# A banded cross-attention and gated FFN block on 8 cores: another order of loads, queues and TensorE steps

## The chip, the cores and the metric

The kernel runs on the 8 cores of one Trainium2 chip. Each core takes 2 of the 16 batches and no core talks to another. The metric is the device time of the slowest core in microseconds (us), as the median over runs. Timed runs carry no profile; the rows below come from one profiled execution.

## The reference, cut to what matters

```python
def layernorm(x): return (x - mean(x)) / sqrt(var(x) + 1e-5)      # over the last axis

# x, ctx: (16, 256, 256) f32; 16 heads of 16
q = layernorm(x); k = v = ctx
scores = einsum('bhqd,bhkd->bhqk', qh, kh) * 0.25
scores = where(abs(i - j) > 64, -inf, scores)
y = einsum('bhqk,bhkd->bhqd', softmax(scores), vh)
x = x + y @ W_proj.T + b_proj
z = layernorm(x)
h = silu(z @ wg.T) * (z @ wu.T)                                    # 256 -> 768
x = x + h @ wd.T                                                   # weights are int32 / 127
```

## The kernel before

Every engine has a program written out by hand, with semaphores for each hand-over; the order of the lines is the order of the work. Per core there are B = 2 batches of 256 tokens (two tiles of 128, so NT = 4 tiles), and 16 heads per batch in groups of 4, so G = 8 groups over both batches, four for each.

**Front.** SP loads X (one DMA per batch), ACT loads the transposed context `ctxT`. DVE norms X (`stats`, `norm1`), TensorE transposes it (`x_turn`). Q and K are split into a high and a low f16 part: `k_high` and `q_high` on ACT, `k_low` on POOL (L279), `q_low` on DVE. DMAs then restack the parts in SBUF: `stack` (L223) writes 128 KB for each of four slots of `Q4` and `K4`, so that one matmul over 64 rows sums all products of high and low parts. Eight stacks serve a batch. Seven of batch 0 go through SP's queue and one through POOL's (L277); of batch 1 again seven and one (L282). POOL also fills the shift rows of `K4` with a memset of 64x2048 for each batch (L272). `operands(b)` is TensorE's wait for the stacks.

**Attention.** For group g TensorE computes scores with queries on the partitions only for their row maxima: `scores_inner` (two banks, bands of 192 keys) and `scores_outer` (one bank). Each begins with matmuls that add the mask: an identity of 64 rows against the 64x64 masks (L648, L628). DVE takes the maxima (`max_inner` 0.96 us, `max_outer` 0.69 us), TensorE turns them (`neg_turn`), ACT copies them (`neg_copy`, L330), and SP's DMA `shift(g)` (L229, 2 KB) writes them as a further row of `Q4`. Then `scoresT(g)` (L683) computes the scores again with keys on the partitions, already shifted, `exps` on ACT (L335) makes probabilities, POOL's `mask` (L299) zeroes what lies outside the band, two heads at a time, and `sum_heads` (L700) multiplies with the values, whose extra columns of ones give the sums; `heads_copy` takes the result out.

TensorE runs these as a software pipeline over steps k = 0 to 7: in step k the maxima of group k, `scoresT(k-2)` in two halves and `sum_heads(k-3)` (its first at k = 4, where two come). `warm_up` (L775) are matmuls without use, in numbers given by FILL: 8, 8 and 4 in the front, 3 and 2 in the steps 0 and 1. `scoresT` rotates over four banks, later two. The order of the waits in TensorE's program matters: in step 2 the whole of `scoresT(0)` stands behind `scores_outer(2)`.

**SP's queue** holds, in this order: X, the stacks of batch 0, `ctxs` (512 KB), the stacks of batch 1, `shift(0)`, the bias, `shift(1)`, the projection weights, the other shifts, the stores. POOL issues the FFN weights (cast from int32 to f16): gate and up once Q4 of batch 0 is there, down once `shift(0)` has landed.

**Second norm and FFN.** `heads_turn`, `divide`, `y_turn`, `yT_copy`, `project`, `residual1` follow for each tile. The inverse root of the second norm is 13 short DVE instructions for a batch (`root_guess`, `root_third`, `root_newton`, L453 to L462). `gate_up` (L752, 8 matmuls), `silu` (ACT), `hidden` (DVE), `hidden_high` (ACT), `hl` (POOL for batch 0, L306; DVE for batch 1) and `down` (L767) run over 13 units; ACT's table for Silu is loaded at the first `silu`. The projection of batch 1 (tiles 2 and 3) runs after `gate_up(0)`.

Of the kernel before, what the change touches and what calls it, by code (L numbers as in the profile page):

```python
# [15 lines left out]
P = 128  # L22
# [15 lines left out]

# [10 lines left out]
VW = 32  # L49

TWO_BANKS = (G - 3) * GROUP
# [3 lines left out]
FILL = (3, 2, 3, 8, 8, 4)  # L55

ROOT_END = 0.5 ** (1 / 3)
ROOT_START = (ROOT_END * 3 / 8) ** (1 / 5)
ROOT_OPS = 3 + 5 * QT

ROOT_GUESS = float(0x5F094000 + (1 << 30))

# [3 lines left out]

GU_BANK = [(0, 1, 2)[n % 3] if n < HT else (0, 1, 2, 5, 6)[(n - HT) % 5] for n in range(NU)]
# [6 lines left out]
def build_program():  # L74
# [23 lines left out]
    with es:  # L98
        psum = es.enter_context(nc.psum_tensor("psum", [P, 8, 512], F32))


# [4 lines left out]
        eps = sb("eps", [P, 1], F32)  # L106
        rstd1 = sb("rstd1", [P, NT], F32)
        xn1 = sb("xn1", [P, NT, D], F32)
        st2 = sb("st2", [P, NT, 6], F32)
        mv2 = sb("mv2", [P, NT, 2], F32)  # L110
        rstd2 = sb("rstd2", [P, NT], F32)
        negvar2 = sb("negvar2", [P, NT], F32)
        newton = sb("newton", [P, NT], F32)
        newton3 = sb("newton3", [P, NT], F32)
# [11 lines left out]
        ident = sb("ident", [P, P], F32)  # L126
        ident_twice = sb("ident_twice", [BLK, 2, BLK], BF16)
        masks = sb("masks", [BLK, 2, BLK], BF16)
        neg = sb("neg", [P, G, 2, GROUP], F32)
# [24 lines left out]
        s_ones_v, s_ones_k, s_vals = sem("vals_ones"), sem("k_rows_filled"), sem("vals_ready")  # L154
        s_zero_q = sem("q_rows_zeroed")
        s_eps = sem("eps_ready")
# [5 lines left out]
        s_q4_last, s_k4_last = sem("q_last_slot_stacked0"), sem("k_last_slot_stacked1")  # L162
# [9 lines left out]
        s_st2, s_mv2, s_rs2, s_xn2 = sem("stats2"), sem("mv2"), sem("rstd2"), sem("normed2")  # L172
# [6 lines left out]
        bank_a, bank_av, bank_in, bank_out = psum[:, 0, :], psum[:, 5, :], psum[:, 6, :], psum[:, 7, :]  # L179

        bank_neg = bank_av[0:GROUP, T:2 * T]

        def slot_rows(dst, slot, b):
            return dst[slot * DH:(slot + 1) * DH, b].rearrange("d (h u) t -> d h (u t)", u=DT)

# [3 lines left out]
        def bank_b(r):  # L189
            return psum[:, 1 + r // 2, (r % 2) * 3 * BLK:(r % 2 + 1) * 3 * BLK]  # L190

        def bank_st(n):
            banks = (3, 4, 6, 7) if n < TWO_BANKS else (3, 4) if n < TWO_BANKS + GROUP else (3, 4, 1, 2)
            return psum[:, banks[n % len(banks)], :]

        def bank_tile(i):

            return psum[:, (7, 6, 3, 4)[i], :]  # L200


        def bank_x2(b, u):
            return (bank_in, (bank_out, bank_av)[b])[u]
# [4 lines left out]
        def bank_down(i):  # L209

            return (bank_out[:, 0:D], bank_out[:, D:2 * D], psum[:, 3, 0:D], psum[:, 4, 0:D])[i]

        with nc.Block() as block:

            @block.sync
            def _(sp):
                for b in range(B):
                    sp.dma_start(X[:, b * QT:(b + 1) * QT, :], x_in[:, b * QT:(b + 1) * QT, :]).then_inc(ld_x[b], 16)

                def stack(dst, parts, b, part, slots, ready, done):  # L220
                    sp.wait_ge(ready, b + 1)
                    for slot in slots:
                        sp.dma_start(slot_rows(dst, slot, b), parts[:, part, b].rearrange("p u t -> p (u t)")).then_inc(done, 16)  # L223


                def shift(g):
# [4 lines left out]
                stack(K4, kparts, 0, 0, (0, 2), s_kh, s_k4[0])  # L231
                stack(K4, kparts, 0, 1, (1, 3), s_kl, s_k4[0])
                stack(Q4, qparts, 0, 0, (0, 1), s_qh, s_q4[0])
                stack(Q4, qparts, 0, 1, (2,), s_ql, s_q4[0])
                sp.dma_start(ctxs[:], ctx_in).then_inc(ld_v, 16)
                stack(K4, kparts, 1, 0, (0, 2), s_kh, s_k4[1])
                stack(K4, kparts, 1, 1, (1,), s_kl, s_k4[1])
                stack(Q4, qparts, 1, 0, (0, 1), s_qh, s_q4[1])
                stack(Q4, qparts, 1, 1, (2, 3), s_ql, s_q4[1])
                shift(0)  # L240
                sp.dma_start(bias[:], bias_in.partition_broadcast(P)).then_inc(ld_bias, 16)
                shift(1)
                sp.dma_start(wpT[:], wp_in).then_inc(ld_wp, 16)
                for g in range(2, G):
                    shift(g)
                for i in range(NT):
                    sp.wait_ge(s_yo, i + 1)
                    sp.dma_start(out[:, i, :], yo[:, i, :]).then_inc(s_o, 16)
                sp.wait_ge(s_o, 16 * NT)

            @block.gpsimd
            def _(pool):
# [8 lines left out]

                for m, (step, cm) in enumerate(((1, -1), (-1, 1))):
                    nc.gpsimd.affine_select(out=masks[:, m], in_=masks[:, m], compare_op=ALU.is_ge, fill=MASKED, base=0,  # L263
                                            pattern=[[step, BLK]], channel_multiplier=cm).then_inc(s_const, 1)

# [3 lines left out]

                pool.wait_ge(s_const, 4)  # L270
                for b in range(B):
                    nc.gpsimd.memset(K4[ROWS:P, b].bitcast(F32), SHIFT_TWICE).then_inc(s_ones_k, 1)  # L272
                    pool.wait_ge(s_ones_k, b + 1)

                    if b == 1:
                        pool.wait_ge(s_ql, 1)
                        pool.dma_start(slot_rows(Q4, SLOTS - 1, 0), qparts[:, 1, 0].rearrange("p u t -> p (u t)")).then_inc(s_q4_last, 16)  # L277
                    pool.wait_ge(s_kh, b + 1)
                    nc.gpsimd.tensor_tensor(kparts[:, 1, b], ctxT[:, b], kparts[:, 0, b], ALU.subtract).then_inc(s_kl, 1)  # L279
                    pool.wait_ge(s_kl, b + 1)  # L280
                    if b == 1:
                        pool.dma_start(slot_rows(K4, SLOTS - 1, 1), kparts[:, 1, 1].rearrange("p u t -> p (u t)")).then_inc(s_k4_last, 16)  # L282

                pool.wait_ge(s_q4[0], 16 * (SLOTS - 1))
                pool.wait_ge(s_q4_last, 16)
                weights(0, wgT, wg_in)
                weights(1, wuT, wu_in)

# [3 lines left out]

                def mask(g):
                    for n0 in range(GROUP * g, GROUP * (g + 1), 2):
                        pool.wait_ge(s_P, n0 + 2)
                        for lo, n, base, step, cm in ((0, WINDOW, WINDOW, 1, -1), (WINDOW, P, 0, -1, 1),
                                                      (BAND, P, 0, 1, -1), (BAND + P, WINDOW, 0, -1, 1)):
                            p = probs[:, n0:n0 + 2, lo:lo + n]
                            nc.gpsimd.affine_select(out=p, in_=p, compare_op=ALU.is_ge, fill=0.0, base=base,  # L299
                                                    pattern=[[0, 2], [step, n]], channel_multiplier=cm).then_inc(s_mk, 1)  # L300

                for g in range(G):
                    mask(g)
                for n in range(HT):
                    pool.wait_ge(s_hh, n + 1)
                    nc.gpsimd.tensor_tensor(hl[:, 0, n], hf[:, n % GU_BUF], hh[:, 0, n], ALU.subtract).then_inc(s_hl[0], 1)  # L306

            @block.scalar
            def _(act):
                for b in range(B):  # L310
                    act.dma_start(ctxT[:, b], ctxT_in[:, b]).then_inc(ld_ct[b], 16)

# [11 lines left out]
                def q_high(b):  # L324
                    act.wait_ge(s_xT, b + 1)
                    nc.scalar.activation(qparts[:, 0, b], bank_in.rearrange("p (u t) -> p u t", u=DT), ACT.Copy).then_inc(s_qh, 1)

                def neg_copy(g):
                    act.wait_ge(s_nT, g + 1)
                    nc.scalar.activation(negT[:, g, :], bank_neg, ACT.Copy, scale=1.0 / SHIFT).then_inc(s_nc, 1)  # L330
# [6 lines left out]
                def heads_copy(g):  # L337
                    act.wait_ge(s_av, g + 1)
                    nc.scalar.activation(heads[:, g], bank_av[:, 0:T], ACT.Copy).then_inc(s_ho, 1)
# [17 lines left out]
                def hidden_high(n):  # L357
# [6 lines left out]
                k_high(1)  # L364
                nc.scalar.activation(vals[:, :, :, DH:VW], eps[:].unsqueeze(2).unsqueeze(3).to_broadcast([P, NT, HEADS, VW - DH]), ACT.Copy,
                                     bias=1.0, scale=0.0).then_inc(s_ones_v, 1)
                q_high(0)
                root(1)

                act.wait_ge(s_warm, 1)  # L370
                nc.scalar.activation(warm[:], eps[:], ACT.Exp)
                q_high(1)
                first, second = range(0, GROUP // 2), range(GROUP // 2, GROUP)
                for k in range(G):
                    if k >= 2:
                        exps(k - 2, first)
                        if k == 2:
                            neg_copy(k)
                        if k == 4:
                            heads_copy(0)  # L380
                        exps(k - 2, second)
                    if k != 2:
                        neg_copy(k)
                    if k == 1:
                        act.wait_ge(ld_v, 16)
                        nc.scalar.activation(vals[:, :, :, 0:DH], ctxs[:].rearrange("p q (h d) -> p q h d", d=DH), ACT.Copy).then_inc(s_vals, 1)
                    if k == G - 1:
                        yT_copy(0)
                    if k >= 4:
# [510 lines left out]
```

## Time and profile before

| | us |
|---|---|
| median of 3 timed runs (93.69 to 94.24) | 94.14 |
| span of the profiled execution, slowest of 8 cores | 92.2 |
| spans of the other cores | 86.8 to 92.2 |
| busy on the slowest core: PE, PEld, DVE, ACT, POOL | 72.9, 50.4, 47.6, 38.9, 35.1 |

The span runs from the first to the last instruction of the slowest core (core 2); a timed run has 1.9 us more than it, for what lies around. PE is TensorE's matmuls, PEld its weight loads, DVE VectorE, ACT ScalarE, POOL GpSimd, SPq the DMA issues of SyncE. PEclk or "clock" is the share of full speed that TensorE was granted.

### The profile page before, as it was taken

The numbers are of one execution on the slowest core, as the hardware profiler recorded it, in microseconds if no ns is written. First come the engines' busy times: TensorE is split into PE (matmuls) and PEld (weight loads), VectorE is DVE, ScalarE is ACT, GpSimd is POOL, SyncE is SP. The second block draws the span as 40 slices with busy tenths as digits, with TensorE's granted clock in tenths as the row PEclk, the third lists the DMA queues.
The fourth block names the chain that finished last, engine by engine and source line by source line (L and its number), as shares of the span: only waits on it lengthen the run. The fifth ranks groups of instructions, "written<-read, shape, count | busy, mean of one in ns | idle before, by whom it ended". The sixth has DMA issues, their size and how long they took to land.

```text
span 92.2 us, 2112 instructions; the slowest of 8 cores (86.8 to 92.2 us)
## 1 busy us (share of the span) xinstructions
PE 72.9 (79%) x648; PEld 50.4 (55%) x648; DVE 47.6 (52%) x119; ACT 38.9 (42%) x94; POOL 35.1 (38%) x90
## 2 busy tenths in 40 slices
PE   0780296359999299989999999988776987899970
PEld 0770296337364255454555477855635865688940
DVE  2407976406334214442284356379552898517980
ACT  1508127200103275352565746781454242646720
POOL 5906607231000077933538757696000053530000
PEclk9999759995555555555899999999999999999999
DMA  0781957999999997000000000000000000000303
GB/s 0 188 259 27 150 59 158 130 263 112 112 123 171 211 174 148 4 4 4 7 1 1 7 1 0 1 7 0 0 0 0 0 0 4 0 7 3 114 0 114
DMA packets 4202, 5.91 MB, mean 64 GB/s; under 512 B 512, under 2 KB 2976, under 8 KB 4192
## 3 DMA queue, kind: packets, MB, share of 16 engines
q1 hardware_dynamic: 3376, 3.82, 23.3%
q0 software_dynamic: 528, 1.44, 10.6%
q10 hardware_dynamic: 288, 0.52, 2.3%
q8 instruction: 5, 0.08, 0.4%
q14 instruction: 5, 0.04, 0.2%
HBM read 4.33 MB, written 0.52 MB: 53 GB/s over the span
## 4 chain that ended last, share of the span: by engine, by line
PE 48%; DMA 18%; DVE 16%; issue 9%; ACT 3%; POOL 1%; DVEq 1%; ACTq 0%; POOLq 0%; SPq 0%
PE psum L683 8%; DMA Q<-negT 7%; DMA X<-x 6%; PE psum L752 6%; DMA Q<-qparts 5%; PE psum L700 5%; PE psum L652 5%; PE psum L767 4%; PE psum L648 4%; DVE xn L434 4%; PE psum L634 3%; PE psum L728 2%; DVE X L511 2%; DVE newton L462 2%; PE psum L665 2%
## 5 line engine op out<-in xcount | busy, mean ns | idle before, releaser
L299 POOL TENSOR_SCALAR_AFFINE_SELECT probs<-probs 128x128 f32<-128x128 f32 (+1 forms) x64 | 20.5, 360 | 10.4 <-ACT probs L335 10.4
L335 ACT ACTIVATE probs<-psum 128x384 f32<-128x384 f32 x32 | 13.8, 485 | 8.1 <-PE psum L683 7.8
L489 DVE TENSOR_REDUCE neg<-psum 128x4 f32<-128x768 f32 x8 | 7.7, 958 | 14.7 <-PE psum L654 14.7
L775 PE MATMUL psum<-ident 128*128 128x128 f32 x56 | 11.5, 375 | 2.8 <-POOL masks L263 2.8
L775 PEld LDWEIGHTS psum<-ident 128*128 128x128 f32 x56 | 10.4, 280 | 3.4 <-issue 3.4
L683 PE MATMUL psum<-Q,K 128*128 128x192 f16 x64 | 9.6, 290 | 1.7 <-DMA Q<-negT 1.7
L330 ACT ACTIVATE negT<-psum 4x256 f16<-4x256 f32 x8 | 3.0, 373 | 16.1 <-PE psum L666 16.1
L306 POOL TENSOR_TENSOR hl<-hf,hh 128x256 f16<-128x256 f32 x6 | 4.0, 675 | 14.2 <-ACT hh L360 14.2
L700 PE MATMUL psum<-probs,vals 128*32 128x192 f32 x128 | 7.8, 369 | 1.0 <-POOL probs L299 0.7
L485 DVE TENSOR_REDUCE neg<-psum 128x4 f32<-128x512 f32 x8 | 5.5, 690 | 5.2 <-PE psum L636 5.1
L683 PEld LDWEIGHTS psum<-Q,K 128*128 128x128 f16 x64 | 6.0, 112 | 4.0 <-issue 2.9
L601 PE MATMUL psum<-ident,xn 128*128 128x128 f32 x16 | 3.0, 317 | 6.2 <-DVE xn L434 6.2
L648 PE MATMUL psum<-masks,ident_twice 64*128 64x128 bf16 x32 | 5.4, 259 | 2.4 <-DMA Q<-qparts 2.4
L527 DVE SCALAR_TENSOR_TENSOR hf<-psum,gs 128x256 f32<-128x256 f32 (+1 forms) x13 | 5.1, 398 | 3.9 <-ACT gs L355 2.5
L654 PE MATMUL psum<-K,Q 128*64 128x192 f16 x32 | 7.1, 313 | 0.0
L652 PE MATMUL psum<-K,Q 128*64 128x192 f16 x32 | 7.0, 313 | 0.0
L360 ACT ACTIVATE hh<-hf 128x256 f16<-128x256 f32 (+1 forms) x13 | 5.2, 397 | 4.2 <-DVE hf L527 3.9
L355 ACT ACTIVATE gs<-psum 128x256 f32<-128x256 f32 (+1 forms) x13 | 4.7, 362 | 5.3 <-PE psum L752 5.2
L767 PE MATMUL psum<-wdT,hh 128*128 128x256 f16 x24 | 5.7, 272 | 0.7 <-POOL hl L306 0.4
L752 PE MATMUL psum<-xh,wgT 128*128 128x256 f16 (+1 forms) x26 | 6.1, 264 | 0.1
L752 PE MATMUL psum<-xl,wgT 128*128 128x256 f16 (+1 forms) x26 | 6.1, 264 | 0.0
L752 PE MATMUL psum<-xh,wuT 128*128 128x256 f16 (+1 forms) x26 | 6.1, 264 | 0.0
(83 smaller groups left out, 139.1 us busy)
## 6 DMA issues: line engine op xcount, KB each, us to landing
K<-kparts SPq DMA_DIRECT2D x7, 128.0 KB, 4.8
Q<-qparts SPq DMA_DIRECT2D x7, 128.0 KB, 9.3
X<-x SPq DMA_DIRECT2D x2, 256.0 KB, 6.0
ctxT_f<-ctxT ACTq DMA_DIRECT2D x2, 256.0 KB, 6.1
ctxs<-ctx SPq DMA_DIRECT2D x1, 512.0 KB, 6.1
out<-yo SPq DMA_DIRECT2D x4, 128.0 KB, 1.9
wgT<-wg POOLq DMA_DIRECT2D x1, 384.0 KB, 12.1
wuT<-wu POOLq DMA_DIRECT2D x1, 384.0 KB, 13.7
```

The source lines that it names most:

```text
L299: nc.gpsimd.affine_select(out=p, in_=p, compare_op=ALU.is_ge, fill=0.0, base=base, pattern=[[0, 2], [step, n]], channel_multiplier=cm).the ...
L335: nc.scalar.activation(probs[:, n], bank_st(n)[:, 0:2 * BAND], ACT.Exp, scale=DH ** -0.5).then_inc(s_P, 1)
L485: nc.vector.tensor_reduce(neg[:, g, 0], bank_a.rearrange("p (r k) -> p r k", r=GROUP), AX_X, ALU.max, negate=True).then_inc(s_mA, 1)
L489: nc.vector.tensor_reduce(neg[:, g, 1].rearrange("p (a r) -> p a r", a=2), psum[:, 1:3, 0:2 * BAND].rearrange("p a (r k) -> p a r k", r=2) ...
L648: mm(sides[:, :, c, :], ident_twice[:].rearrange("p a k -> p (a k)"), m.unsqueeze(1).to_broadcast([BLK, 2, BLK]), start=c == 0, stop=False ...
L652: mm(bank_b(r)[0:BLK], q[:, BLK:2 * BLK], k[:, 0:3 * BLK], start=False, stop=r % 2 == 1, skip_group_check=True)
L654: last = mm(bank_b(r)[BLK:P], q[:, 2 * BLK:3 * BLK], k[:, BLK:4 * BLK], start=False, stop=r % 2 == 1, skip_group_check=True)
L683: last = mm(bank_st(n)[:, q * BAND:(q + 1) * BAND], K4[:, b, h0 + r, q * P:(q + 1) * P], Q4[:, b, h0 + r, q * WINDOW:q * WINDOW + BAND], s ...
L700: last = mm(bank_av[VW * r:VW * (r + 1), q * WINDOW:q * WINDOW + BAND], vals[:, b * QT + q, h0 + r, :], probs[:, GROUP * g + r, q * BAND:( ...
L752: last = mm(bank_gu(n)[:, half * T + lo:half * T + hi], w[:, u, j * P:(j + 1) * P], part[:, b, u, lo:hi], start=u == 0 and v == 0, stop=u ...
L767: last = mm(bank_down(b * QT + q), part[:, b, j, q * P:(q + 1) * P], wdT[:, j, :], start=j == 0 and v == 0 and (b == 1 or q == 0), stop=j ...
L775: mm(bank[:, 0:P], ident[:], ident[:], start=True, stop=True)
```

## The change

It rewrites the schedule; the arithmetic stays, but for the inverse root.

- Loads: X and ctxT of batch 0, then of batch 1, all on SP. The stacks of K stay on SP; those of Q of batch 0 are shared by SP and ACT; those of batch 1, `ctxs`, bias and projection weights go to ACT's queue. SP then has the shifts alone. POOL issues no stacks; gate and up weights wait for `ctxs` instead of Q4.
- The memsets: DVE fills K4 and Q4 of batch 0, POOL those of batch 1 and the ones of the values.
- The masks are spread once to 128 partitions, and added with one matmul of 128 rows per bank (256 columns).
- `neg_copy` moves from ACT to DVE. `scoresT` rotates over three banks. The first half of `scoresT(0)` stands ahead of `scores_outer(2)`; `sum_heads` begins at k = 3.
- POOL masks four heads at a time (two for the last group), adds the bias and takes the root with `pow`. ACT loads the Silu table before the last `heads_copy`.
- The fill is 8, 10 and 6, and 5 and 5 in the steps 0 and 1.
- `project(0)` comes before `sum_heads(5)`, `project(1)` before `scoresT(7)`; the projection of batch 1 follows `gate_up(2)`; `down(3)` stands ahead of `x2_turn(1)`, `down(4)` ahead of `gate_up(6)`.

```diff
 # SyncE
+                sp.dma_start(X[:, 0:QT, :], x_in[:, 0:QT, :]).then_inc(ld_x[0], 16)
+                sp.dma_start(ctxT[:, 0], ctxT_in[:, 0]).then_inc(ld_ct[0], 16)
+                sp.dma_start(X[:, QT:NT, :], x_in[:, QT:NT, :]).then_inc(ld_x[1], 16)
+                sp.dma_start(ctxT[:, 1], ctxT_in[:, 1]).then_inc(ld_ct[1], 16)
...
+                k_stack(0, 0, (0, 2))
+                k_stack(0, 1, (1, 3))
+                q_stack(0, 0, 0)
+                q_stack(0, 1, 2)
+                k_stack(1, 0, (0, 2))
+                k_stack(1, 1, (1, 3))
+                for g in range(G):
...
                     sp.wait_ge(s_nc, g + 1)
                     sp.dma_start(Q4[ROWS:ROWS + 1, b, h0:h0 + GROUP, :], negT[:, g, :]).then_inc(s_sh[g], 16)
 # GpSimd
+                k_low(0)
+                pool.wait_ge(s_kl, 1)
+                nc.gpsimd.memset(Q4[ROWS:P, 1].bitcast(F32), 0.0).then_inc(s_zero_q, 1)
+                pool.wait_ge(s_zero_q, 2)
+                k_low(1)
+                pool.wait_ge(ld_v, 16)
                 weights(0, wgT, wg_in)
                 weights(1, wuT, wu_in)
                 pool.wait_ge(s_sh[0], 16)
                 weights(2, wdT, wd_in)
...
+                    nc.gpsimd.tensor_tensor(rstd2[:, t], var2[:, t], neghalf[:], ALU.pow).then_inc(s_rs2, 1)
+                for g in range(G - 1):
+                    mask(g, GROUP)
+                    if g in (1, 2):
...
+                        add_bias(2 * (g - 1))
+                        add_bias(2 * (g - 1) + 1)
+                    if g == G - 2:
+                        pool.wait_ge(s_half, 1)
+                        root2(0)
+                mask(G - 1, 2)
                 for n in range(HT):
                     pool.wait_ge(s_hh, n + 1)
                     nc.gpsimd.tensor_tensor(hl[:, 0, n], hf[:, n % GU_BUF], hh[:, 0, n], ALU.subtract).then_inc(s_hl[0], 1)
+                    if n == 1:
+                        root2(1)
 # ScalarE
                 q_high(0)
                 root(1)
+                q_stack(0, 0, 1)
+                q_stack(0, 1, 3)
+                act.dma_start(ctxs[:], ctx_in).then_inc(ld_v, 16)
+                k_high(1)
...
                 q_high(1)
+                q_stack(1, 0, 0)
+                q_stack(1, 0, 1)
+                q_stack(1, 1, 2)
+                q_stack(1, 1, 3)
+                act.dma_start(bias[:], bias_in.partition_broadcast(P)).then_inc(ld_bias, 16)
+                act.dma_start(wpT[:], wp_in).then_inc(ld_wp, 16)
...
+                for g in range(G - 1):
+                    exps(g, range(0, 2))
+                    if g >= 2:
+                        heads_copy(g - 2)
+                    exps(g, range(2, GROUP))
+                exps(G - 1, range(0, 2))
                 heads_copy(G - 3)
+                exps(G - 1, range(2, GROUP))
+                act.wait_ge(s_warm, 2)
+                nc.scalar.activation(warm[:], eps[:], ACT.Silu)
                 heads_copy(G - 2)
                 heads_copy(G - 1)
                 x2_high(0)
 # VectorE
+                for g in range(G - 1):
                     max_inner(g)
                     max_outer(g)
+                    neg_copy(g)
+                max_inner(G - 1)
+                max_outer(G - 1)
+                divide(0)
+                neg_copy(G - 1)
+                divide(1)
+                yT_copy(0)
                 yT_copy(1)
                 residual1(0)
                 residual1(1)
+                spread2(0)
                 norm2(0)
                 x2_low(0)
 # TensorE
-                        for c, m in ((0, before), (2, behind)):
-                            mm(sides[:, :, c, :], ident_twice[:].rearrange("p a k -> p (a k)"),
-                               m.unsqueeze(1).to_broadcast([BLK, 2, BLK]), start=c == 0, stop=False, skip_group_check=True)
+                        mm(sides[:, :, 0:3:2, :], ident_b[:], mask_in[:].unsqueeze(1).to_broadcast([P, 2, 2, BLK]),
+                           start=True, stop=False, skip_group_check=True)
...
+                        if n >= 3:
+                            pe.wait_ge(s_P, n - 2)
...
                 for k in range(G):
+                    mask_inner(k)
                     scores_inner(k)
+                    if 1 <= k < 3:
                         neg_turn(k - 1)
+                    if k >= 2:
                         scoresT(k - 2, first)
+                    mask_outer(k)
+                    scores_outer(k)
+                    if k < 2:
+                        warm_up(FILL_STEP[k])
                     if k == G - 1:
                         heads_turn(0)
+                    if k >= 2:
                         scoresT(k - 2, second)
+                    if k >= 3:
                         sum_heads(k - 3)
+                    if k >= 2:
                         neg_turn(k)
+                heads_turn(1)
+                scoresT(G - 2, first)
                 y_turn(0)
+                scoresT(G - 2, second)
                 y_turn(1)
                 project(0)
+                sum_heads(G - 3)
                 project(1)
+                scoresT(G - 1, range(GROUP))
                 sum_heads(G - 2)
+                x2_turn(0)
                 sum_heads(G - 1)
+                gate_up(0)
                 heads_turn(2)
                 heads_turn(3)
+                gate_up(1)
                 y_turn(2)
                 y_turn(3)
+                gate_up(2)
                 project(2)
                 project(3)
+                for n in range(3, HT):
                     gate_up(n)
+                    down(n - 3)
+                down(HT - 3)
                 x2_turn(1)
                 for n in range(HT, NU):
+                    if n < HT + 2:
+                        down(n - 2)
+                    gate_up(n)
+                    if n >= HT + 3:
                         down(n - 3)
```

## Rows read from the trace of the kernel before

**Rows 1.** The page: granted clock in 40 slices of 2.3 us.

```profile
PEclk9999759995555555555899999999999999999999
```

**Rows 2.** Cores: span and mean granted clock.

```profile
core 1: 86.8 us, clock 0.921
```

**Rows 3.** Chain that ended last: start, us, what.

```profile
14.28 5.01 DMA Q<-qparts
...
25.49 6.16 DMA Q<-negT
...
56.76 0.11 PE psum L666
```

**Rows 4.** Timeline of the front: start, us, instruction.

```profile
8.53 2.36 DVE L434 TENSOR_SCALAR xn<-X,mv,rstd 128x256 f32<-128x256 f32 x2
...
8.94 1.80 POOL L272 MEMSET K<- 64x2048 f32 x1
...
14.53 0.73 DVE L434 TENSOR_SCALAR xn<-X,mv,rstd 128x256 f32<-128x256 f32 x2
...
16.88 0.55 POOL L282 DMA_DIRECT2D K<-kparts  x1 [0.60 <-POOL kparts L279]
17.43 2.52 SPq L223 DMA_DIRECT2D Q<-qparts  x4
```

**Rows 5.** SP's stacks (L223): time to landing.

```profile
DMA to landing us min/median/max: 3.3/5.8/10.6
```

**Rows 6.** DMA issues of the page: count, KB, median us to landing.

```profile
out<-yo SPq DMA_DIRECT2D x4, 128.0 KB, 1.9
...
K<-kparts POOLq DMA_DIRECT2D x1, 128.0 KB, 7.9
```

**Rows 7.** Core 4, step 0 at full clock, start of step 1.

```profile
17.30 0.27 PE L648 MATMUL psum<-masks,ident_twice 64*128 64x128 bf16 x2 [2.49 <-DMA Q<-qparts]
...
18.86 0.94 PE L775 MATMUL psum<-ident 128*128 128x128 f32 x6
...
19.73 0.28 PE L648 MATMUL psum<-masks,ident_twice 64*128 64x128 bf16 x2
```

**Rows 8.** Core 2: the first instruction of `scoresT(0)`.

```profile
31.78 1.44 PE L683 MATMUL psum<-Q,K 128*128 128x192 f16 x8 [1.75 <-DMA Q<-negT]
```

**Rows 9.** Core 2: step 5 at full clock and the start of step 6.

```profile
45.25 0.28 PE L648 MATMUL psum<-masks,ident_twice 64*128 64x128 bf16 x2
...
46.25 0.50 PE L683 MATMUL psum<-Q,K 128*128 128x192 f16 x4
...
48.79 0.28 PE L648 MATMUL psum<-masks,ident_twice 64*128 64x128 bf16 x2
```

**Rows 10.** Groups by form: busy us, mean ns.

```profile
L299 POOL TENSOR_SCALAR_AFFINE_SELECT probs<-probs 128x256 f32<-128x256 f32 x32 | 12.5, 414 | 0.0
L299 POOL TENSOR_SCALAR_AFFINE_SELECT probs<-probs 128x128 f32<-128x128 f32 x32 | 9.6, 306 | 10.4 <-ACT probs L335 10.4
L306 POOL TENSOR_TENSOR hl<-hf,hh 128x256 f16<-128x256 f32 x6 | 4.0, 675 | 14.2 <-ACT hh L360 14.2
...
L335 ACT ACTIVATE probs<-psum 128x384 f32<-128x384 f32 x32 | 13.8, 485 | 8.1 <-PE psum L683 7.8
...
L339 ACT ACTIVATE heads<-psum 128x256 f32<-128x256 f32 x8 | 3.0, 371 | 3.9 <-PE psum L700 3.8
```

**Rows 11.** Core 2, timeline from the projection to `x2_turn(1)`.

```profile
60.00 0.42 DVE L511 TENSOR_TENSOR X<-psum,X 128x256 f32<-128x256 f32 x1
...
61.34 0.17 DVE L453 TENSOR_SCALAR negvar<-mv 128x2 f32<-128x2 f32 x1
...
66.66 0.27 PE L752 MATMUL psum<-xh,wgT 128*128 128x256 f16 x1
...
69.98 1.97 PE L728 MATMUL psum<-wpT,yT 128*128 128x256 f32 x8 [1.19 <-ACT yT L343]
...
78.32 0.63 PE L601 MATMUL psum<-ident,xn 128*128 128x128 f32 x4 [0.58 <-DVE xn L434]
```

**Rows 12.** The chain: the eight matmuls of one `gate_up`.

```profile
80.36 0.87 PE psum L752 x8
```

More of the change, by code:

```diff
@@ L229, in shift @@
                     sp.dma_start(Q4[ROWS:ROWS + 1, b, h0:h0 + GROUP, :], negT[:, g, :]).then_inc(s_sh[g], 16)
[L231 to L245, printed above, removed]
                 for i in range(NT):
@@ L325, in q_high, with q_stack @@
                     act.wait_ge(s_xT, b + 1)
[L326 to L330, printed above, removed]
+                    nc.scalar.activation(qparts[:, 0, b], bank_x(b).rearrange("p (u t) -> p u t", u=DT), ACT.Copy).then_inc(s_qh, 1)
+                def q_stack(b, part, slot):
+                    act.wait_ge((s_qh, s_ql)[part], b + 1)
+                    act.dma_start(slot_rows(Q4, slot, b), stacked(qparts, part, b)).then_inc(s_q4[b], 16)
                 def exps(g, heads_):
@@ L372, in _ @@
                 q_high(1)
[L373 to L389, printed above, removed]
-                        heads_copy(k - 3)
@@ L391, in _ @@
-                exps(G - 2, first)
-                exps(G - 2, second)
-                exps(G - 1, first)
+                q_stack(1, 0, 0)
[4 more added lines that the diff above has]
+                act.dma_start(wpT[:], wp_in).then_inc(ld_wp, 16)
+                act.wait_ge(ld_v, 16)
+                nc.scalar.activation(vals[:, :, :, 0:DH], ctxs[:].rearrange("p q (h d) -> p q h d", d=DH), ACT.Copy).then_inc(s_vals, 1)
@@ L513, in residual1, with spread2, norm2 @@
                     nc.vector.bn_stats(st2[:, i, :], X[:, i, :]).then_inc(s_st2, 1)
+                def spread2(b):
+                    t = slice(b * QT, (b + 1) * QT)
+                    variance(b, st2, mv2, s_st2, s_mv2)
+                    dve.wait_ge(s_mv2, (b + 1) * QT)
+                    nc.vector.tensor_scalar(var2[:, t], mv2[:, t, 1], EPS, None, ALU.add).then_inc(s_va2, 1)
+                def norm2(b):
+                    dve.wait_ge(s_rs2, b + 1)
+                    norm(b, mv2, rstd2, xn2, s_xn2)
                 def x2_low(b):
@@ L622, in scores_outer, with mask_inner @@
+                def mask_inner(g):
+                    if g >= 1:
+                        pe.wait_ge(s_mB, g)
+                    for a in range(2):
+                        sides = psum[:, INNER + a, 0:2 * BAND].rearrange("p (r c k) -> p r c k", r=2, c=3)
+                        mm(sides[:, :, 0:3:2, :], ident_b[:], mask_in[:].unsqueeze(1).to_broadcast([P, 2, 2, BLK]),
+                           start=True, stop=False, skip_group_check=True)
                 def scores_outer(g):
                     b, h0 = g // NG, g % NG * GROUP
-                    before, behind = masks[:, 0], masks[:, 1]
@@ L847, in _ @@
-                for n in range(NU - 5, NU):
+                for n in range(NU - 3, NU):
                     down(n)
```

332 lines of the change are left out of this document (132 added, 200 removed).

## The prediction

> **What bounds the kernel now.** I read the granted clock first, then the chain of waits, then the timeline. The clock line of the slowest core is at half from slice 9 to slice 18, about 21 to 44 us [rows 1]. The core with the highest mean clock, 0.921, ends at 86.8 us, 5.4 before the slowest [rows 2]: much of the time is TensorE at 1.2 instead of 2.4 GHz. The chain has two long transfers in that half: the last stack of Q of batch 0, 5.01 us, until which no score can start (19.3), and `shift(0)`, 2 KB that take 6.16 us and land at 31.65 [rows 3]. The shift is late because it stands in SP's queue behind the stacks of batch 1, which land up to 10.6 us after their issue [rows 4, 5]. From step 5 on TensorE runs steps of 3.54 us at full clock with hardly a gap [rows 9]. After step 7 (56.9, rows 3) it is a chain through all engines to `gate_up(0)` at 66.66 [rows 3, 11], and then mostly TensorE to the end at 92.2.
>
> All times below are in the profiled execution (span 92.2, core 2); a timed run has 94.14 − 92.2 = 1.94 us more.
>
> **Front: −1.1 us.** The order of the loads brings X forward, but the norm does not gain by it: `k_low(0)` and the memset behind it on POOL hold up the two `xn` instructions, 2.36 us with the memset of 1.80 beside them against 0.73 without [rows 4]. In the new program POOL again does `k_low(0)` and a memset of the same size back to back, and ACT's root again stands behind `k_high(0)`. So I leave the end of `xn` where it is (gain between 0 and the 1.6 us of the hold-up). The last stack is now issued by ACT at about 13.7 instead of 14.28 by POOL, and for its landing I take 4.6 us, between SP's least, 3.3, and the 5.01 of now [rows 3, 5]. Scores start at 18.4 instead of 19.4. The larger fill (10 and 6) covers most of the gap before it; the gap had been 2.4 us on most cores.
>
> **Steps 0 and 1.** Core 4 shows step 0 at full clock with three fills: 2.43 us, of which the fills are 0.94 at most, 0.21 each in a row [rows 7]. Two more fills cost 0.43 in step 0, three more 0.64 in step 1. The full-height masks change no column count (two times 256 for four times 128), but drop two changes of weights: `scores_inner` takes 1.00 [rows 9], and I take 0.75 (bounds 0.7 and 1.0). Step 2 begins at 18.4 + 2.6 + 2.9 = 23.9. The fills cost nothing as long as the shift is later, which it is.
>
> **`shift(0)`: −5.0 us.** It is issued at about 22.4. Ahead of it in SP's queue are now four stacks of K of batch 1 (issued by 17.5) instead of seven stacks and `ctxs`. A stack alone costs about 0.9 us of all 16 DMA engines: in the interval of about 14 us from the last stacks of batch 0 to the shift's landing the engines worked off 12 stacks and `ctxs`. From 18.0 K's four need 3.5 us; the ACT queue gets as much in turn, and POOL's weights some 1 us: the queue is free at 26, and the shift lands at 26.8, 4.4 us after its issue. Bounds: 1.9, what a store takes with no load beside it [rows 6], and the 6.16 of now [rows 3]. TensorE is ready at 24.9 and waits 1.9 us. `scoresT(0)` starts at 26.8 instead of 31.78 [rows 8]. Whether another queue helps at all is seen in one pair of rows: POOL's stack, issued at 16.88, landed after 7.9 us, SP's issued from 17.43 on after up to 10.6 [rows 4 to 6]. The Trainium skill, "DMA: Bandwidth & Descriptors", section "Issuing engines are not separate DMA queues", says that transfers of all issuers share the same 16 engines and that several issuers save only issue time; the rival on the shift below is what that would do here. Putting the stacks of Q, bias and projection weights behind ACT costs ACT about 5 us of issue before 21 us, where it has no other work; the price if exps(0) came earlier would be that wait.
>
> **From `scoresT(0)` to step 5: −4.4 us if the clock holds.** Before, this took 45.25 − 31.78 = 13.5 us, all at half clock [rows 1, 8, 9]. At full clock: rest of step 2 1.8 us; step 3 0.75 + 0.45 + 0.57 + 0.45, then `sum_heads(0)` waits for POOL. Four selects on four heads: 414 ns is 256 elements and 306 is 128, so 512 are about 0.63, and the group 2 × 0.41 + 2 × 0.63 = 2.1 us (bounds 2.1 and 2.9, eight selects as now) [rows 10]; they begin only after the fourth exp. Exps end at 29.1, masks at 31.3, step 4 begins at 32.5. The steady step: two exps, a copy and two exps are 4 × 0.485 + 0.37 = 2.3 us on ACT, then 2.1 on POOL, then `sum_heads` one step later: that loop needs 6.7 us for two steps, and TensorE's own work is 3.54 − 0.25 = 3.3. So 3.35 a step, and step 5 begins at 35.85 instead of 45.25. The third bank fewer and the `neg_copy` on DVE (0.4 us in 1.3 us of idle time a step) cost nothing here; with a longer POOL the loop sets the step.
>
> **Steps 5 to 7: −0.5 us.** Before 11.65 us. Now 3 × 3.35, plus one `heads_turn` 0.44 and a wait of 0.65 for `heads_copy(3)`, which ACT does only after two exps: 11.15, end at 47.0.
>
> **From step 7 to `gate_up(0)`: +2.1 us.** Before 9.8. The early projection puts 2 us of matmuls [rows 11], `heads_turn(1)` and `sum_heads(5)` ahead of `scoresT(7)`, which starts 4.75 us after step 7. The last exps end at +7.4; POOL takes the root at +6.5 (residual to variance takes 1.5 us [rows 11]; I take 0.3 for `pow`, bounds 0.1 and 1.5, no row has it) and selects until +9.5; `sum_heads(7)`, `heads_copy(7)` and the high part follow, `gate_up(0)` at +11.9, that is 58.9. The 13 DVE instructions saved for the root (2.9 us) buy nothing, because `x2_high(0)` stands behind `heads_copy(7)` on ACT.
>
> **FFN: +2.0 us.** Before 92.2 − 66.66 = 25.6. The hidden table load and the filled wait of 1.19 us [rows 11] are gains of some 1.2 us in the first units. But LN2 of batch 1: `project(3)` ends 6.1 us after `gate_up(0)` instead of 5.3, hidden(1) waits for the variance (7.8), `pow` waits on POOL behind `hl(1)` (9.4), and hidden(3) on DVE waits for `norm2(1)` until 10.65. `down(3)`, which stands ahead of `x2_turn(1)`, needs hidden(3), its high part and `hl(3)` (0.675 on POOL [rows 10]): 12.4. So `x2_turn(1)` is at +12.85 against 78.32 − 66.66 = 11.7 [rows 11]; behind it `down(4)` waits for `hl(4)`, whose high part stands behind `x2_high(1)`: +15.4, and `gate_up(6)` starts at 15.8 against 80.36 − 66.66 = 13.7 [rows 11, 12]. From there TensorE is full in both, and the end is 27.6 after `gate_up(0)`.
>
> Sum at full clock: 58.9 + 27.6 = 86.5, or 88.4 timed.
>
> **The clock.** In all eight cores the half clock began within 2 us after a gap of 1.5 to 4.9 us of TensorE, and lasted until `sum_heads` had begun. The gap before the scores nearly goes, the one before `scoresT(0)` is still 1.9 us, and the metric is the slowest of 8. All of the stretch to step 5 at half clock costs 4.2 us (13.5 − 0.3 against 9.05). `sum_heads` now comes a step earlier; I take a half-clock stretch of half that cost on the slowest core, +2.2. Forecast: 88.4 + 2.2 = **90.6 us**; its own range 89.5 to 92.
>
> **Rivals.**
> 1. The clock holds on all cores: 88.4. For: core 4 kept it through steps 0 and 1 after a gap of 2.49 [rows 7]. Against: later that same core lost it.
> 2. The shift comes no sooner after its issue, since the DMA engines and not the queue are the limit: landing 22.4 + 6.2 = 28.6, +1.8; the gap of 3.7 us brings the half clock until step 5, +4.2: 94.4, no change.
> 3. Slower: the clock is at half from step 0 on. Then the fills cost 0.43 each, steps 0 and 1 take 4.4 us each, `scoresT(0)` is at 28.5, and with 13.2 us to step 5 and one more half-clock step (+2.2) the time is 88.4 + 1.7 + 4.2 + 2.2 = 96.5. It decides from half clock lasting beyond step 5. For: six of eight cores fell at 18 to 21 us. Against: the gap that preceded it is largely filled.
> 4. POOL is the bound: selects of 2.9 us for a group and `pow` at 1.5 us: +0.4 a step over five steps and +1.2 twice on top of the forecast: 95.0.
>
> **Chances.** Forecast 0.38, rival 1 0.26, rival 2 0.13, rival 3 0.09, rival 4 0.08, rest 0.06 (faster than all of these, by a front that gains the 1.6 us). A measurement of this kernel tells about 1% from no change, so faster means under 93.2. That is the forecast, rival 1 and the rest, and a part of 2 and 4: 0.75; within 1% 0.13; slower 0.12. Range 87.2 to 94.5.
>
> **What would show it.** Right: scores near 18.4, the shift's transfer near 4.4 us, `scoresT(0)` near 27, steps of 3.35 us, 12 us from the end of step 7 to `gate_up(0)`, and `x2_turn(1)` 12.9 us after that. Wrong: a shift that takes 6 us, half clock in more than seven slices, a `pow` over 1 us, or an FFN as long as before.

## The result and the profile after

| | before | after |
|---|---|---|
| median of timed runs, us | 94.19 (93.69 to 95.66, 4 runs) | 101.22 (100.61 to 101.95, 4 runs) |
| span of the profiled execution, slowest core | 92.2 (core 2) | 99.6 (core 5) |
| spans of all cores | 86.8 to 92.2 | 96.7 to 99.6 |

The changed kernel is slower: ratio 1.0751, 95% interval 1.0661 to 1.0841. The forecast was 90.6 us. The spans differ by 7.4 us, the medians by 7.0, so the profiled executions show the loss. Some executions of a kernel run in a slower state, with a lower clock on one die (four of the cores); the ratios leave these out, so they are not exactly the quotients of the medians, and of a4_load_late (three of its eight runs are in its ratio) the profile is such an execution and only its other die, cores 0 to 3, is read.

The page of after: busy TensorE and granted clock in 40 slices of 2.49 us.

```profile
PE   0880899499105899789869984749996832999970
...
PEclk9999999999975589999999999655999997559999
```

Before had one stretch at half clock, of nine slices [rows 1]. After has three: about 27 to 37 us, 62 to 70 and 82 to 90. The first is much shorter than before. The other two are new, and each begins behind slices in which TensorE is mostly idle (4, 7 and 4 tenths busy, and 3 and 2). Cores 2 to 5 have all three. On cores 0, 1, 6 and 7 the clock does not fall again near 82 us, but the second stretch lasts longer, as on core 0 (99.5 us, nearly the slowest) until about 75 us:

```profile
PEclk9999999999995555999999999855569999999996
```

The chain that ended last in after, core 5: start, us, what.

```profile
13.10 5.56 DMA Q<-qparts
18.65 0.24 issue
18.89 0.38 PE psum L597 x2
...
23.17 7.76 DMA Q<-negT
31.07 0.80 PE psum L641 x4
...
38.14 0.29 PE psum L597 x2
38.88 0.45 PE psum L641 x4
...
53.87 0.44 PE psum L671 x4
...
60.57 0.72 POOL rstd L292
61.39 1.09 DVE xn L426 x2
62.48 0.51 issue
62.99 1.09 PE psum L563 x4
64.08 1.48 PE psum L656 x16
...
66.97 1.87 PE psum L715 x8
...
77.77 0.70 POOL rstd L292
...
80.55 0.68 POOL hl L307
81.36 0.60 PE psum L728 x4
...
84.27 1.01 PE psum L728 x4
85.28 1.71 PE psum L715 x8
```

Line numbers are those of the new kernel: L597 is `mask_inner`, L641 `scoresT`, L656 `sum_heads`, L563 `x2_turn`, L715 `gate_up`, L728 `down`, L292 the `pow`, L307 `hl` on POOL. Read against [rows 3, 8, 11, 12]:

| stage | before, core 2 | forecast | after, core 5 |
|---|---|---|---|
| scores start | 19.43 | 18.4 | 18.89 |
| `shift(0)`: issue, length | 25.49, 6.16 | 22.4, 4.4 | 23.17, 7.76 |
| `scoresT(0)` starts | 31.78 | 26.8 | 31.07 |
| from there to step 5 | 13.5 | 9.05, and 2.2 for the clock | 10.9 |
| end of step 7 | 56.87 | 49.2, clock included | 53.87 |
| from there to `gate_up(0)` | 9.8 | 11.9 | 13.1 |
| `gate_up(0)` to `x2_turn(1)` | 11.7 | 12.85 | 14.9 |
| `gate_up(0)` to the end of the span | 25.5 | 27.6 | 32.6 |

Until the end of step 7 the change gains 3.0 us; it loses 3.3 from there to `gate_up(0)` and 7.1 in the FFN. 3.3 + 7.1 − 3.0 is the 7.4 of the spans. So the front is ahead and the tail is where the time went. The 3.0 us compare the two slowest cores; in the median of the eight cores step 7 ends 1.8 us sooner, and the spread over the cores of the kernel before (5.6 us) is larger than that. TensorE's idle time in the FFN, timeline of after, core 5 (what stands in brackets is the idle time ahead of the instruction and what ended it):

```profile
81.36 0.27 PE L728 MATMUL psum<-wdT,hh 128*128 128x256 f16 x1 [1.50 <-POOL hl L307]
...
81.85 0.63 PE L563 MATMUL psum<-ident,xn 128*128 128x128 f32 x4
84.27 0.37 PE L728 MATMUL psum<-wdT,hh 128*128 128x256 f16 x1 [1.80 <-POOL hl L307]
```

`x2_turn(1)` does not wait for its own input, it stands behind `down(3)`, which waited 1.50 us for `hl(3)`; and `down(4)` behind it waits 1.80 for `hl(4)`. `gate_up(6)` after that takes 1.71 us against 0.87 for one before [rows 12]: half clock.

### The profile page after: what moved, and what is told of

The parts are those of the page before. It is cut to its first block, busy times and chain, and to the rows that moved or that the text cites. A ratio compares the mean times of both kernels' runs of the same rounds, so it can differ in the third digit from the quotient of the medians.

```text
span 99.6 us, 2030 instructions; the slowest of 8 cores (96.7 to 99.6 us)
## 1 busy us (share of the span) xinstructions
PE 71.1 (71%) x639; PEld 51.5 (52%) x639; DVE 46.2 (46%) x102; ACT 34.8 (35%) x85; POOL 34.8 (35%) x68
## 3 DMA queue, kind: packets, MB, share of 16 engines
q1 hardware_dynamic: 2656, 2.90, 14.9%
## 4 chain that ended last, share of the span: by engine, by line
PE 43%; DVE 14%; DMA 13%; issue 12%; ACT 9%; POOL 3%; DVEq 0%; ACTq 0%; POOLq 0%; SPq 0%
PE psum L715 10%; DMA Q<-negT 8%; PE psum L656 7%; DMA Q<-qparts 6%; PE psum L641 4%; PE psum L728 4%; DVE xn L426 4%; ACT probs L335 4%; PE psum L615 3%; PE psum L688 3%; PE psum L563 3%; PE psum L597 2%; PE psum L671 2%; ACT hh L360 2%; POOL hl L307 2%
## 5 line engine op out<-in xcount | busy, mean ns | idle before, releaser
L335 ACT ACTIVATE probs<-psum 128x384 f32<-128x384 f32 x32 | 14.1, 499 | 23.7 <-PE psum L641 23.7
L283 POOL TENSOR_SCALAR_AFFINE_SELECT probs<-probs 128x256 f32<-128x256 f32 (+2 forms) x36 | 16.3, 488 | 10.1 <-ACT probs L335 10.1
L641 PE MATMUL psum<-Q,K 128*128 128x192 f16 x64 | 9.0, 261 | 6.5 <-DMA Q<-negT 5.7
L735 PE MATMUL psum<-ident 128*128 128x128 f32 x68 | 12.2, 352 | 0.0
L735 PEld LDWEIGHTS psum<-ident 128*128 128x128 f32 x68 | 11.5, 262 | 0.2
L307 POOL TENSOR_TENSOR hl<-hf,hh 128x256 f16<-128x256 f32 x6 | 4.0, 668 | 16.8 <-ACT hh L360 16.8
L641 PEld LDWEIGHTS psum<-Q,K 128*128 128x128 f16 x64 | 5.0, 101 | 9.1 <-issue 7.8
L728 PE MATMUL psum<-wdT,hh 128*128 128x256 f16 x24 | 6.6, 294 | 4.1 <-POOL hl L307 3.6
L715 PE MATMUL psum<-xh,wgT 128*128 128x256 f16 (+1 forms) x26 | 7.4, 307 | 2.3 <-DVE xl L483 1.5
L656 PE MATMUL psum<-probs,vals 128*32 128x192 f32 x128 | 7.5, 355 | 1.9 <-ACT heads L339 1.8
L451 DVE TENSOR_SCALAR negT<-psum 4x256 f16<-4x256 f32 x8 | 3.3, 411 | 9.6 <-PE psum L630 9.6
L715 PE MATMUL psum<-xl,wgT 128*128 128x256 f16 (+1 forms) x26 | 7.4, 307 | 0.0
L563 PE MATMUL psum<-ident,xn 128*128 128x128 f32 x16 | 3.4, 352 | 5.2 <-DVE xn L426 5.2
L715 PE MATMUL psum<-xh,wuT 128*128 128x256 f16 (+1 forms) x26 | 7.1, 298 | 0.0
L715 PE MATMUL psum<-xl,wuT 128*128 128x256 f16 (+1 forms) x26 | 7.1, 298 | 0.0
L426 DVE TENSOR_SCALAR xn<-X,mv,rstd 128x256 f32<-128x256 f32 x8 | 5.3, 704 | 3.0 <-POOL rstd L292 2.7
L728 PE MATMUL psum<-wdT,hl 128*128 128x256 f16 x24 | 6.6, 296 | 0.0
## 6 DMA issues: line engine op xcount, KB each, us to landing
wuT<-wu POOLq DMA_DIRECT2D x1, 384.0 KB, 12.4
```

Source lines behind the costliest of these rows:

```text
L335: nc.scalar.activation(probs[:, n], bank_st(n)[:, 0:2 * BAND], ACT.Exp, scale=DH ** -0.5).then_inc(s_P, 1)
L426: nc.vector.tensor_scalar(xn[:, i, :], X[:, i, :], mv[:, i, 0:1], rstd[:, i:i + 1], ALU.subtract, ALU.mult).then_inc(s_xn, 1)
L563: last = nc.tensor.transpose(dst[:, q * P:(q + 1) * P], src[:, b * QT + q, u * P:(u + 1) * P], ident[:])
L641: last = mm(bank_st(n)[:, q * BAND:(q + 1) * BAND], K4[:, b, h0 + r, q * P:(q + 1) * P], Q4[:, b, h0 + r, q * WINDOW:q * WINDOW + BAND], s ...
L656: last = mm(psum[VW * r:VW * (r + 1), SUMS, q * WINDOW:q * WINDOW + BAND], vals[:, b * QT + q, h0 + r, :], probs[:, GROUP * g + r, q * BAN ...
L715: last = mm(bank_gu(n)[:, half * T + lo:half * T + hi], w[:, u, j * P:(j + 1) * P], part[:, b, u, lo:hi], start=u == 0 and v == 0, stop=u ...
```

## The experiments

All four are edits of the changed kernel, one part each, timed side by side on one chip with the kernel before (median 94.48 us). The changed kernel was timed in an earlier set, so each is compared with it through the ratios to the kernel before: the difference of two ratios, times 94.4 us. Its interval is the root of the sum of the squares of the two half widths, about 0.012 or 1.2 us.

| | median, us | ratio to before | against the changed kernel |
|---|---|---|---|
| changed kernel | 101.22 | 1.0751 (1.0661 to 1.0841) | |
| a1_fill_tail | 98.74 | 1.0441 (1.0346 to 1.0535) | −2.9 ± 1.2 us |
| a2_ffn_order | 97.76 | 1.0373 (1.0302 to 1.0444) | −3.6 ± 1.1 us |
| a3_proj_early | 99.81 | 1.0618 (1.0536 to 1.0700) | −1.3 ± 1.1 us |
| a4_load_late | 102.93 | 1.0965 (1.0879 to 1.1051) | +2.0 ± 1.2 us |

### a1_fill_tail: TensorE kept busy ahead of the FFN

```diff
                 sum_heads(G - 2)
+                pe.wait_ge(s_nc, G)
+                pe.wait_ge(s_y, QT)
+                warm_up(6, MISC)
                 x2_turn(0)
                 sum_heads(G - 1)
+                pe.wait_ge(s_P, B * HEADS)
+                warm_up(5)
```

> The changed kernel with TensorE kept busy where it idles before the FFN: six fills ahead of x2_turn(0) and five between sum_heads(7) and gate_up(0). Nothing on the chain of data is moved. Theory A (the clock falls in the two gaps of 1.7 and 1.5 us, and sum_heads(7), gate_up(0) and the first units at half clock are a price of their own): the granted clock stays near 1 from 60 us on, gate_up(0) takes 0.87 instead of 1.87 us and starts 0.5 to 1 us sooner after step 7, and the time falls by 1.5 to 2.5 us, to 98.7 to 99.7. Theory B (that stretch is set by exps, selects and pow, not by TensorE): gate_up(0) stays 13.1 us behind step 7, the time moves by less than 0.5 us.

Cores of a1_fill_tail, three of eight:

```profile
core 1: 94.6 us, clock 0.958
...
core 4: 97.2 us, clock 0.919
...
core 6: 94.0 us, clock 0.946
```

The mean clock was 0.875 to 0.909 in after and is 0.919 to 0.958 here. The timeline of core 4, the slowest, where the fills are L735:

```profile
59.86 1.60 PE L735 MATMUL psum<-ident 128*128 128x128 f32 x12
61.51 0.63 PE L563 MATMUL psum<-ident,xn 128*128 128x128 f32 x4
62.66 0.86 PE L656 MATMUL psum<-probs,vals 128*32 128x192 f32 x16 [0.51 <-POOL probs L283]
63.44 1.38 PE L735 MATMUL psum<-ident 128*128 128x128 f32 x10
64.96 0.27 PE L715 MATMUL psum<-xh,wgT 128*128 128x256 f16 x1
```

`x2_turn(0)` takes 0.63 us instead of 1.09, `sum_heads(7)` 0.86 instead of 1.5, and the first matmul of `gate_up(0)` 0.27 instead of 0.37 with its followers at 0.42. The eight matmuls of `gate_up(0)` are through in 1.0 us instead of 1.87. `gate_up(0)` comes 0.7 us sooner behind the end of step 7 on every core, so most of the gain lies behind it. Theory A holds, and the gain is a little over the size it gave. Eleven matmul calls without use (two records each in the rows) make the kernel 2.9 us faster. They are the counterpart of a fill that stood between `sum_heads(6)` and `sum_heads(7)` in the kernel before and that the change took out.

This run also gives the FFN without the clock in it: on all eight cores `x2_turn(1)` is 13.7 us behind `gate_up(0)` and `gate_up(6)` 16.5. Seven of the cores need 26.0 us from `gate_up(0)` to the last `down`, against 22.7 on all cores before and 28.2 to 30.0 in after. So of the loss in the FFN 2.2 to 4.0 us belong to half clock and 3.3 us to the order of work together with `pow` in the place of the 13 instructions on DVE; no run here separates these two. Core 4 needs 27.7, since its clock falls once more at `gate_up(6)`, behind the same two waits of 1.50 and 1.80 us that the timeline of after shows. The seven other cores here have these two waits as well and keep full clock behind them, and so do cores 0, 1, 6 and 7 of after: a wait of this length does not bring half clock every time. The last store of core 4 also ends 4.5 us behind its last matmul, against 2.7 to 2.9 on the others, which is a further part of its 97.2 us.

### a2_ffn_order: the order of before from `gate_up(3)` on

```diff
                 for n in range(3, HT):
                     gate_up(n)
-                    down(n - 3)
-                down(HT - 3)
+                    if n == 3:
+                        down(0)
+                down(1)
                 x2_turn(1)
+                down(2)
                 for n in range(HT, NU):
-                    if n < HT + 2:
-                        down(n - 2)
-                    gate_up(n)
-                    if n >= HT + 3:
+                    if n < HT + 3:
                         down(n - 3)
-                for n in range(NU - 3, NU):
+                    gate_up(n)
+                    if n >= HT + 5:
+                        down(n - 5)
+                for n in range(NU - 5, NU):
                     down(n)
```

> The changed kernel with the order of before on TensorE from gate_up(3) on: x2_turn(1) behind down(1) instead of down(3), five units held back for the end instead of three. Theory A (x2_turn(1) stands behind down(3), which waits for hl(3) on POOL, and what is late there moves the rest): x2_turn(1) comes 12 to 13 us after gate_up(0) instead of 14.9, gate_up(6) at 15 to 16 instead of 18.3, and the time falls by 2 to 3 us. Theory B (the pow behind hl(1) on POOL makes norm2(1) late, and the order only shows it): x2_turn(1) waits for xn, 13.5 to 14 us after gate_up(0), the time falls by 0 to 1 us. The end with more buffered units costs nothing in either.

The chain of a2_ffn_order, core 5, the slowest:

```profile
67.47 1.87 PE psum L715 x8
...
77.81 0.48 POOL hl L307
78.43 0.70 POOL rstd L292
...
81.22 0.68 POOL hl L307
82.03 0.69 PE psum L728 x4
82.72 1.05 PE psum L715 x8
```

`gate_up(0)` at 67.47, half clock and all, is what after had. But `x2_turn(1)` now starts 13.0 to 13.1 us behind it on six cores and 14.1 on two (after: 14.9 to 16.1), and `gate_up(6)` at 14.8 to 16.0 (after: 18.1 to 19.0). The last `down` ends at 24.1 to 25.8 instead of 28.2 to 30.0. The gain of 3.6 us is a little more than theory A gave. Theory B has a share: the `pow` row above is on the chain behind `hl(1)`, and on no core does `x2_turn(1)` come back to the 11.7 of before. In the mean of the eight cores `x2_turn(1)` comes 2.2 us sooner, `gate_up(6)` 3.3 and the last `down` 3.9: 2.2 us come from the two `down` that no longer stand ahead of `x2_turn(1)`, 1.1 from `down(4)`, which no longer stands ahead of `gate_up(6)`, and the rest lies behind, where no core falls to half clock any more.

### a3_proj_early: the projection of batch 1 as before

```diff
-                gate_up(0)
                 heads_turn(2)
                 heads_turn(3)
-                gate_up(1)
+                gate_up(0)
                 y_turn(2)
                 y_turn(3)
-                gate_up(2)
                 project(2)
                 project(3)
+                gate_up(1)
+                gate_up(2)
```

> The changed kernel with heads_turn(2) and (3) ahead of gate_up(0), and y_turn and project of tiles 2 and 3 directly behind it, as before. Theory A (the late projection of batch 1 is what delays variance, pow, norm2(1) and so x2_turn(1)): project(3) ends 1.5 to 2 us sooner, x2_turn(1) 1 to 2 us sooner after gate_up(0), and the time falls by 1 to 1.5 us. Theory B (pow waits on POOL for its turn behind hl(1), whenever the variance is there; hl(1) hangs on gate_up(1) and (2), which this edit puts later): x2_turn(1) stays or comes later, the time stays within 0.5 us or grows by up to 1.

The chain of a3_proj_early, core 6, the slowest:

```profile
67.53 1.94 PE psum L671 x8
69.47 1.72 PE psum L715 x8
...
72.22 1.97 PE psum L688 x8
...
76.90 0.67 POOL hl L307
77.57 0.66 POOL rstd L292
...
81.12 0.68 PE psum L728 x4
```

`x2_turn(1)` is 11.9 to 12.4 us behind `gate_up(0)`, 2.5 to 4.2 less than in after. `gate_up(0)` itself starts 1.0 us later behind `scoresT(7)`, as the transposes of the heads (L671, 1.94 us at half clock) stand ahead of it. The gain is 1.3 us, as theory A said, but its interval reaches down to 0.1, and the size is in part chance: about half of what the order gained in the FFN was lost again to the clock. Core 0 and core 3:

```profile
PEclk9999669999975579999999999955599999999999
...
PEclk9999999999985579999999999855799888568887
```

On cores 0 and 1, which keep full clock in the tail, the last `down` ends 24.3 and 24.7 us behind `gate_up(0)`, as early as in a2_ffn_order and some 4 us sooner than in after. On the other six it ends at 26.2 to 27.4, in the mean of all eight 2.3 us sooner than in after; their granted clock is 0.81 from about 77 us on, and on five of them it falls to half once more near 84 us. `pow` still stands behind `hl(1)` in these rows, so B's mechanism is there, but it did not take the gain away.

### a4_load_late: less behind the shift

```diff
 # GpSimd
-                pool.wait_ge(ld_v, 16)
+                pool.wait_ge(s_sh[0], 16)
                 weights(0, wgT, wg_in)
                 weights(1, wuT, wu_in)
-                pool.wait_ge(s_sh[0], 16)
                 weights(2, wdT, wd_in)
 # ScalarE
-                act.dma_start(bias[:], bias_in.partition_broadcast(P)).then_inc(ld_bias, 16)
-                act.dma_start(wpT[:], wp_in).then_inc(ld_wp, 16)
                 act.wait_ge(ld_v, 16)
                 nc.scalar.activation(vals[:, :, :, 0:DH], ...
+                act.wait_ge(s_sh[0], 16)
+                act.dma_start(bias[:], bias_in.partition_broadcast(P)).then_inc(ld_bias, 16)
+                act.dma_start(wpT[:], wp_in).then_inc(ld_wp, 16)
```

> The changed kernel with the gate and up weights, the bias and the projection weights issued only when shift(0) has landed. Ahead of the shift stay the stacks and ctxs. Theory A (the 16 DMA engines work off all that is issued, from whatever queue, before the 2 KB of the shift): about 2.25 MB of 4-byte source less stand ahead of it, and the shift takes 4 to 6 us instead of 7.8, scoresT(0) starts near 28 instead of 31.1; the time falls by 1.5 to 3 us, if no later wait for the weights takes it back. Theory B (the shift waits in its own queue behind the four stacks of K of batch 1): nothing in SP's queue changes, the shift still takes 7 to 8 us, the time stays within 0.5 us.

I read cores 0 to 3. The chain of a4_load_late, core 2, from 22 to 45 us:

```profile
23.99 4.15 DMA Q<-negT
...
28.21 0.34 ACTq L379
...
28.59 0.45 ACTq L380
...
29.14 0.50 ACT probs L334
...
31.86 6.63 DMA Q<-negT
38.49 0.25 issue
38.74 0.34 PE psum L641 x2
```

In the same view of after, core 2, the first of these rows is

```profile
22.42 7.79 DMA Q<-negT
```

`shift(0)` takes 4.10 to 5.63 us on cores 0 to 3 instead of 6.67 to 7.79, and `scoresT(0)` starts at 27.7 to 28.7 instead of 30.0 to 30.9. Nothing in SP's queue was changed, so theory B falls as an account of those 2 to 3 us, and the mechanism of theory A is shown: what other queues have in flight delays these 2 KB. (What the edit takes from ahead of the shift is about 1.9 MB of source, gate and up weights, bias and projection weights; the 2.25 MB expected are those of three weights.) The busy share of the 16 DMA engines in tenths, for before (core 2, slices of 2.3 us), after (core 5, 2.49 us) and this run (core 2, 2.48 us):

```profile
DMA  0781957999999997000000000000000000000303
...
DMA  0765969999999560000000000000000000000303
...
DMA  1869499999816999100000000000000000000303
```

`shift(0)` lands at 31.65 and 30.93 us in the first two, in slices of 9 tenths; here it lands at 28.14, in the slice in which they run out of work. The second long row shows it once more. It is `shift(2)`, issued at 31.86, when SP has only shifts left to issue; it takes 6.63 us, because gate and up weights, bias and projection weights are now under way at that time. `scoresT(2)` waits for it, up to 2.7 us, where after has no such wait. Two issues on ACT (0.34 and 0.45 us) also stand ahead of the first exp. Step 5 starts at 40.8 to 42.4 on these cores against 40.7 to 43.6 in after: the gain is given back. Theory A's mechanism is right and its time is wrong; the backlog was only moved from one shift to another. Why the timed runs are 2.0 us slower, while the spans of cores 0 to 3 are alike (96.2 to 99.2, and 96.7 to 99.5), stays open. In the three runs behind the ratio the slowest core takes 101.1 to 101.8 us, against 99.0 to 100.4 in the changed kernel, so the loss is there, but no trace shows such a core.

## Why the prediction was wrong

The forecast was 90.6 us and even the upper end, 94.5, was missed. The miss is 10.9 us in the span: 4.7 until the end of step 7, 1.2 from there to `gate_up(0)`, 5.0 in the FFN.

**Front.** Scores start at 18.89 for 18.4. The slow `xn` instruction is as long as before (2.01 us on the chain), though it ends 0.6 us sooner (10.30 for 10.90); so the last stack is issued at 13.10, not 13.7, but it took 5.56 us, not 4.6. Half a microsecond of the miss.

**`shift(0)`: the largest single step, +3.8 us.** I took 4.4 us of landing time from the number of transfers ahead of it in SP's queue, and gave ACT's and POOL's queues only a share. It took 7.76, and on cores 0 to 3 of after no less than 6.67. That is rival 2 in its mechanism, and beyond it in size (6.2). a4 shows the cause: transfers of the other queues. The upper bound of 6.16, the value of before, was no bound. Stacks, `ctxs`, gate and up weights were in flight in before too; new ahead of the shift are the bias and the projection weights (issued by ACT at 19.84 and 20.46; in before by SP at 26.27 and 30.34, behind the shift). Above all the shift is issued 2.3 us sooner into much the same backlog: it lands at 30.93 against 31.65, only 0.7 us sooner. TensorE waits 5.75 us for it, where 1.9 were forecast. The rule of the Trainium skill that the prediction cited ("DMA: Bandwidth & Descriptors", section "Issuing engines are not separate DMA queues") is what this trace and a4 show; the prediction had given it a chance of 0.13.

**From `scoresT(0)` to step 5: right in size, in part by luck.** 10.9 us for 11.25 with its share of clock (10.6 to 12.6 on the eight cores). The forecast had 1.8 for the rest of step 2, 3.9 for step 3 with a wait of `sum_heads(0)` for POOL, 3.35 for step 4 and 2.2 for the clock. Core 5 needs 3.0, 4.0 and 3.9: the wait for POOL did not come, the half clock cost less than 2.2, and step 4, at full clock, is 0.6 longer by waits for ACT. `scores_inner` with the full-height mask takes 38.88 − 38.14 = 0.74 us for 0.75. **Steps 5 to 7:** 3.61 a step for 3.35, since each `sum_heads` waits some 0.45 us for `heads_copy`, which stands behind two exps on ACT; 11.9 us in all for 11.15. I had counted ACT's work and not TensorE's place in the loop.

**Step 7 to `gate_up(0)`: sign and mechanism right, 13.1 for 11.9.** `pow` takes 0.70 us, which I had put at 0.3, and the selects of the last group begin behind it. And the clock: a stretch with idle times of 1.74 and 1.46 us falls to half, so `x2_turn(0)` and `sum_heads(7)` take 1.1 us more together. Not all of that reaches `gate_up(0)`: with both at full clock in a1 it comes 0.7 us sooner.

**FFN: +2.0 forecast, +7.1 measured.** The chain that I followed is the one that a1 shows at full clock, link for link, each a little late (times behind `gate_up(0)`, core 4 of a1_fill_tail):

| | forecast | a1_fill_tail |
|---|---|---|
| `project(3)` ends | 6.1 | 6.3 |
| `pow` of batch 1 starts | 9.4 | 9.7 |
| `norm2(1)` ends and hidden(3) can start on DVE | 10.65 | 11.5 |
| `x2_turn(1)` | 12.85 | 13.7 |
| `gate_up(6)` | 15.8 | 16.6 |

So this term was mis-sized by 0.8 us at its `x2_turn(1)` and by 1.3 at its end (3.3 for 2.0). The rest, 2.2 to 4.0 us, is the other step that failed: the prediction charged half clock only ahead of step 5 and put it at nothing in the FFN. It had counted the waits of TensorE in the tail, found that they cost 2 us, and not asked what a TensorE that waits costs in clock. Its own first reading of before was that half clock follows gaps of 1.5 to 4.9 us. It forecast new waits in the tail itself, and gave them no clock.

**Rivals.** Rival 1, rival 3 and rival 4 did not happen: half clock ended before step 5, and the groups of selects did not set the step. None of the rivals had its place in the FFN, though the forecast itself put a loss there. The slower side was given 0.12 and placed in the attention, where the change in fact gained.

**What stays open.** The three gains (2.9, 3.6, 1.3 us) sum to 7.8 us, a little more than the 7.0 lost, but each has an interval of more than 1 us, all three shorten the same tail and partly recover the same half clock, and no two were run together. Whether the changed front with the old tail beats the kernel before was not tried; nor was the root back on DVE, which would tell the price of `pow` from that of the order, nor a later issue of the stacks of batch 1, which would show how far `shift(0)` can fall. How much of the 7.76 us comes from the transfers of ACT's queue and how much from K's stacks in SP's own is open too.

## What to carry to other kernels

When a schedule lets an engine wait in a new place, charge the wait twice: once for its length and once for what the clock may do behind it, in every stage and not only where the old trace shows half clock. The second charge is a range: behind the same two waits of 1.5 and 1.8 us four cores of after fell to half clock and four did not. For a small transfer on the critical chain count all bytes in flight from all queues at the moment of its issue; putting it on a queue with few others did not make it faster here, and moving bulk loads behind it only hit the next small transfer. And ask of each instruction in an in-order program what stands behind it: the places of `down(2)`, `down(3)` and `down(4)` ahead of batch 1 cost 3.6 ± 1.1 us with the clock behind them, about as much as the change had won until the end of step 7 (3.0 us on the slowest cores).

## What the runs showed of the hardware that was not expected

- A DMA of 2 KB, with only such DMAs left to issue on its queue, took 6.63 us with other loads of some 1.5 MB as written issued just before it (a4_load_late, core 2; three times 384 KB, 256 and 128), and 7.8 us in after.
- `pow` on POOL over 128x2 numbers takes 0.70 us, about as much as a subtraction over 128x256 (0.67).
- Eleven calls of a matmul without use, in gaps of 1.5 to 1.7 us, are worth 2.9 ± 1.2 us, and lift the mean clock of the cores from 0.875–0.909 to 0.919–0.958.
- The granted clock is not only full or half: in the tail of six cores of a3_proj_early and of two of a2_ffn_order it was 0.81 over whole stretches (a2_ffn_order, core 5: all of 84 to 94 us), and the eight matmuls of a `gate_up` took 1.05 us there (a2_ffn_order, core 5), against 0.87 at full and 1.71 at half clock.
